# Mixer kernels from broadcast attention weights on VectorE, a re-ordered prologue, one input ring, transposed sums

## The diff under test

The kernels of the mixers are no longer TensorE products. One TensorE product per tile with a 0/1 selection (`sel`) puts each sample's attention weights on its 32 partitions; VectorE multiplies them with the mixer weights (8 per output, innermost), sums over the 8 and masks (`mixw.0` to `.2`). The bias rows come from a transposed copy of the weights times the bias table (`turned`, `product`, `rows`, `rowlow`), with 8 instead of 32 rows in each of the high and low parts; their sum over the 8 falls to the mixer product with `ones`. The prologue's steps become part of the engines' lists: `latw.0` stands between `hidden.1` and `logits`, `latw.1` behind `logits`; all three mixers' kernels are made before `k0:0`. pack1, pack2 and pack3 are cut into two or three column ranges, and all loads go out on SyncE's ring in a new order. `sum0` and `sum1` are transposes, no longer products with the identity. VectorE's waits on itself use one counter, and `quantize` issues `absmax` ahead of the reciprocal. PSUM banks are written out in the list (the same round).

```diff
-P2, P2_COLS = columns(("ksel", KH * P), ("delta", C), ("dmask", BT), ("wk", KH * CONDS * C),
-                      ("bk", KH * CONDS * 2 * C), ("cwT", P), ("side", 1))
-P3, P3_COLS = columns(("qkv", Q * 3 * HE0), ("conv", SHIFTS * P), ("bqk", 2 * HE0), ("bv", HE0), ("mask", H0),
-                      ("vmask", BT), ("vsel", BT * P), ("wo", D), ("gate0", Q * NE0),
...
+P1_FIRST = P1["w1"].start
+P2_FIRST = P2["wk"].start + C * KE
+P3_PARTS = (0, P3["vmask"].start, P3["gate0"].start, P3_COLS)
...
+        weight.0 weight.1 weight.2 weight.3 weight.4 weight.5 weight.6 phase:0 gates hp:0 weight.7 weight.8 weight.9
...
-        kernels.0 y0:0 y0:1 weight.0 weight.1 latw.0 q0:0 weight.2 q0:1 soft0:0 kernels.1 wide0:0 turnp0:0 sum0:0
...
+        gelu.0 gelu.1 latw.0 attexp identb ctx latw.1 rows.0 y0:0 y0:1 rows.1 rows.2 weight.0 weight.1 q0:0 weight.2
+        q0:1 soft0:0 wide0:0 turnp0:0 sum0:0 soft0:1 weight.3 weight.4 gates phase:0 wide0:1 weight.5 weight.6
...
-        pairs.0 kernels.0 k0:0 latw.0 k0:1 soft0:0 v0:0 sum0:0 vb0:0 soft0:1 kernels.1 o0:0 x1:0 v0:1 sum0:1
...
+        soft latw.0 share mixw.0 product.0 latw.1 rowlow.0 mixw.1 product.1 product.2 rowlow.1 rowlow.2 mixw.2 k0:0
+        k0:1 soft0:0 v0:0 sum0:0 vb0:0 soft0:1 o0:0 x1:0 v0:1 sum0:1 magnitude.0 magnitude.1 vb0:1 magnitude.2
...
-        kernels.0 latw.0 mix0:0 mix0:1 qk0:0 vt0:0 qk0:1 score0:0 kernels.1 vrep0:0 turnp0:0 score0:1 val0:0 sum0:0
-        latw.1 out0:0 vt0:1 phase:0 turnp0:1 vrep0:1 conv:0 sum0:1 kernels.2 hturn:0 val0:1 out0:1 latgate:0 up.0:0
...
+        hidden.0@0 ctx@1 hidden.1@2 latw.0@3 logits@4 latw.1@5 attb@6 turned@7 mix0:0@0 mix0:1@1 qk0:0@2 vt0:0@3
+        qk0:1@4 score0:0@5 vrep0:0@6 turnp0:0@7 score0:1@0 val0:0@1 sum0:0@2 out0:0@3 vt0:1@4 phase:0@5 turnp0:1@6
+        vrep0:1@7 conv:0@0 sum0:1@1 hturn:0@2 val0:1@3 out0:1@4 latgate:0@5 up.0:0@6 phase:1@7 turnf:0@0 up.1:0@1
...
-        sp.dma_start(p1, t["pack1"]).then_inc(S["p1_in"], 16)
-        sp.dma_start(x[:, :, :], t["x"].rearrange("(i p) n -> p i n", p=P)).then_inc(S["x_in"], 16)
+        def columns_of(tile, src, lo, hi, landed):
+            sp.dma_start(tile[:, lo:hi], src[:, lo:hi]).then_inc(S[landed], 16)
+
+        columns_of(p1, t["pack1"], 0, P1_FIRST, "p1_in")
+        columns_of(p1, t["pack1"], P1_FIRST, P1_COLS, "p1_rest_in")
+        columns_of(p2, t["pack2"], 0, P2_FIRST, "p2_in")
         sp.dma_start(fc1T[:, :, :], t["fc1T"].rearrange("(k p) n -> p k n", p=P)).then_inc(S["latent_in"], 16)
         sp.dma_start(expert, t["expert"].rearrange("(k p) n -> p k n", p=P)).then_inc(S["latent_in"], 16)
+        sp.dma_start(x[:, :, :], t["x"].rearrange("(i p) n -> p i n", p=P)).then_inc(S["x_in"], 16)
+        columns_of(p2, t["pack2"], P2_FIRST, P2_COLS, "p2_rest_in")
+        for lo, hi, landed in zip(P3_PARTS, P3_PARTS[1:], ("p3_in", "p3_mid_in", "p3_rest_in")):
+            columns_of(p3, t["pack3"], lo, hi, landed)
         for k in range(BUFFERS):
             load(k)
...
+        g.memset(sel, 1.0).then_inc(S["selected"], 1)
+        pool.wait_ge(S["selected"], 1)
+        g.affine_select(out=sel, in_=sel, compare_op=ALU.is_ge, fill=0.0, base=0, pattern=[[1, NT * P]],
+                        channel_multiplier=-C).then_inc(S["selected"], 1)
+        pool.wait_ge(S["selected"], 2)
+        g.affine_select(out=sel, in_=sel, compare_op=ALU.is_ge, fill=0.0, base=C - 1, pattern=[[-1, NT * P]],
+                        channel_multiplier=C).then_inc(S["selected"], 1)
...
-            elif name == "pairs":
-
-                pool.wait_ge(S["p2_in"], 16)
-                pool.wait_ge(S["shares_out"], 1)
-                g.tensor_tensor(pair[n], shares.rearrange("p (h c b) -> p c h b", h=KH, c=CONDS)[:, n].unsqueeze(3)
-                                .broadcast_to([P, KH, B, C]),
-                                p2[:, P2["delta"]].unsqueeze(1).unsqueeze(1).broadcast_to([P, KH, B, C]), ALU.mult)\
-                    .then_inc(S["paired"], 1)
...
-        act.dma_start(p2, t["pack2"]).then_inc(S["p2_in"], 16)
-        act.dma_start(p3[:, :], t["pack3"]).then_inc(S["p3_in"], 16)
...
+            elif name == "rows":
+                after(act, S, "product", i, n)
+                copy(rows[:, n, :], product[n]).then_inc(S["rows_high"], 1)
...
-            v.reciprocal(scale, peak).then_inc(S["inverted_peak"], 1)
             r = (0, 3) if which == "1" else (3, 4)
             v.tensor_scalar(small[:, i, 12 + r[0]:12 + r[1]], dequant[:, r[0]:r[1]], peak, None, ALU.mult)\
                 .then_inc(S["absmax" + which], 1)
-            inverted[0] += 1
-            dve.wait_ge(S["inverted_peak"], inverted[0])
+            done(v.reciprocal(scale, peak))
             done(v.tensor_scalar(scale, scale, QB, None, ALU.mult))
-            v.tensor_scalar(src, src, scale, MAGIC, ALU.mult, ALU.add).then_inc(S["rounded" + which], 1)
...
+            if name == "soft":
+                dve.wait_ge(S["p1_rest_in"], 16)
+                dve.wait_ge(S["logits"], 1)
+                v.tensor_tensor(att, bank("logits", 0)[0:B, 0:CONDS * KE], p1[0:B, P1["b2"]], ALU.add)\
+                    .then_inc(S["raised"], 1)
+                dve.wait_ge(S["raised"], 1)
+                done(v.tensor_reduce(att_max, att3, AX_X, ALU.max))
+                v.tensor_tensor(att3, att3, spread(att_max), ALU.subtract).then_inc(S["below"], 1)
+            elif name == "share":
+                dve.wait_ge(S["exped"], 1)
+                done(v.tensor_reduce(att_sum, att3, AX_X, ALU.add))
+                done(v.reciprocal(att_sum, att_sum))
+                v.tensor_tensor(att3, att3, spread(att_sum), ALU.mult).then_inc(S["shared"], 1)
+                dve.wait_ge(S["shared"], 1)
+
+                v.tensor_copy(att2.rearrange("b (c d k) -> b c d k", c=CONDS, d=2)[:, :, :, 0:KE],
+                              att3.unsqueeze(2).broadcast_to([B, CONDS, 2, KE])).then_inc(S["doubled"], 1)
+            elif name == "mixw":
+
+                dve.wait_ge(S["p2_rest_in" if n else "p2_in"], 16)
+                dve.wait_ge(S["attb"], 1)
+                wk = p2[:, P2["wk"]].rearrange("p (c m) -> p c m", c=CONDS)[:, n, :]
+                done(v.tensor_tensor(
+                    weighted.rearrange("p (i o k) -> p i o k", i=NT, k=KE),
+                    wk.rearrange("p (o k) -> p o k", k=KE).unsqueeze(1).broadcast_to([P, NT, C, KE]),
+                    bank("attb", 0)[:, 0:NT * CONDS * KE].rearrange("p (i c k) -> p c i k", i=NT, c=CONDS)[:, n]
+                    .unsqueeze(2).broadcast_to([P, NT, C, KE]), ALU.mult))
+                done(v.tensor_reduce(agg, weighted.rearrange("p (m k) -> p m k", k=KE), AX_X, ALU.add))
+                v.tensor_tensor(mix[:, n, :, :, :], agg.rearrange("p (i o) -> p i o", i=NT)
+                                .unsqueeze(2).broadcast_to([P, NT, BT, C]),
+                                p2[:, P2["dmask"]].unsqueeze(1).unsqueeze(3).broadcast_to([P, NT, BT, C]), ALU.mult)\
+                    .then_inc(S["mixw"], 1)
+            elif name == "product":
+
+                dve.wait_ge(S["turned"], 1)
                 dve.wait_ge(S["p2_in"], 16)
-                dve.wait_ge(S["shares_out"], 1)
-                v.tensor_tensor(pair[n], shares.rearrange("p (h c b) -> p c h b", h=KH, c=CONDS)[:, n].unsqueeze(3)
-                                .broadcast_to([P, KH, B, C]),
-                                p2[:, P2["delta"]].unsqueeze(1).unsqueeze(1).broadcast_to([P, KH, B, C]), ALU.mult)\
-                    .then_inc(S["first_paired"], 1)
-            elif name == "kernels":
+                v.tensor_tensor(
+                    product[n].rearrange("r (b o) -> r b o", b=B),
+                    bank("turned", 0)[0:PAIR, n * B:(n + 1) * B].unsqueeze(2).broadcast_to([PAIR, B, C]),
+                    p2[0:PAIR, P2["bias"]].rearrange("r (c o) -> r c o", c=CONDS)[:, n].unsqueeze(1)
+                    .broadcast_to([PAIR, B, C]), ALU.mult).then_inc(S["product"], 1)
+            elif name == "rowlow":
                 after(dve, S, "rows_high", i, n)
-
-                v.tensor_tensor(mix[:, n, :, :, :], bank(name, i, n)[:, 0:NT * C].rearrange("p (i o) -> p i o", i=NT)
-                                .unsqueeze(2).broadcast_to([P, NT, BT, C]),
-                                p2[:, P2["dmask"]].unsqueeze(1).unsqueeze(3).broadcast_to([P, NT, BT, C]), ALU.mult)
-
-                v.tensor_tensor(rows[C:2 * C, n, :], bank(name, i, n)[C:2 * C, TOKENS:2 * TOKENS],
-                                f32(rows[C:2 * C, n, :]), ALU.subtract).then_inc(S["rows_low"], 1)
+                v.tensor_tensor(rows[C:PAIR, n, :], product[n][C:PAIR, :], f32(rows[C:PAIR, n, :]), ALU.subtract)\
+                    .then_inc(S["rows_low"], 1)
...
+            elif name == "attb":
+
+                pe.wait_ge(S["shared"], 1)
+                pe.wait_ge(S["selected"], 3)
+                claim(name, i)
                 for k in range(NT):
-                    for h in range(KH):
```

(140 more changed lines are left out.)

203 lines of the change are left out of this document (68 added, 135 removed).

## The program it belongs to

```python
# conditional mixer: L0_cond, L1_cond, L1_cond2 (own weights each), K=8
h = gelu(embedding @ W0 + b0); h = gelu(h @ W1 + b1)
att = softmax(h @ W2 + b2)                              # (b, 8)
agg_w = einsum('bk,koi->boi', att, weight[..., 0])      # 32 x 32 kernel per sample
agg_b = att @ bias_k
out = einsum('boi,bih->boh', agg_w, x) + agg_b[:, :, None]

x = x + L0_attn(L0_cond(x))        # 8 heads of 8, softmax over 32 tokens
x = x + L0_ffn(L0_cond2(x))        # layernorm(relu(h up)^2 down + gate * h fc1 expert fc2)
x = x + L1_attn(L1_cond(x))        # layernorm, 8-bit activations, ternary weights, rope, 32 heads
x = x + L1_ffn(L1_cond2(x))        # 16 experts, top 2, silu(g) * u, down
```

## The kernel as it stood

| | |
|---|---|
| time, median of 3 (lowest to highest) | 164.38 us (164.21 to 164.52) |
| span of the profiled execution | 162.2 us (cores 159.4 to 162.2) |
| TensorE matmul / weight load busy | 133.7 us (82%) / 103.4 us (64%) |
| VectorE / ScalarE / GpSimd busy | 87.0 us (54%) / 66.9 us (41%) / 62.8 us (39%) |
| chain that ended last | PE 73%, DVE 12%, ACT 5%, DMA 4%, issue 4% |
| granted TensorE clock, core 0 | 0.989 |
| DMA | 18.09 MB, mean 111 GB/s |

### Its profile

The page is one execution under the profiler, slowest core; times in us unless marked ns, Lnnn a source line. Parts: engine busy times, 40 slices in busy tenths (PEclk is TensorE's granted clock), DMA queues, the critical chain, the costliest instruction groups (busy, mean ns, idle before and its releaser), DMA issues.

```text
span 162.2 us, 2191 instructions; the slowest of 8 cores (159.4 to 162.2 us)
## 1 busy us (share of the span) xinstructions
PE 133.7 (82%) x801; PEld 103.4 (64%) x801; DVE 87.0 (54%) x196; ACT 66.9 (41%) x139; POOL 62.8 (39%) x69
## 2 busy tenths in 40 slices
PE   0074899999999999969899463859699999999991
PEld 0063758868568757857678242448387779998780
DVE  0002120765819414988965889969947354920431
ACT  3025104445864769902692242463671242303010
POOL 4000300916599891041089536538000059640200
PEclk9999999999999999999999999599999999999999
DMA  4999999720245865000007433224100002000011
GB/s 99 262 293 294 348 315 328 253 105 18 112 137 173 219 154 185 0 2 0 0 8 204 131 113 102 68 81 174 77 4 0 0 2 69 0 0 0 0 65 65
DMA packets 6266, 18.09 MB, mean 111 GB/s; under 512 B 496, under 2 KB 752, under 8 KB 6128
## 3 DMA queue, kind: packets, MB, share of 16 engines
q1 hardware_dynamic: 5968, 15.69, 30.8%
q10 hardware_dynamic: 288, 2.27, 5.0%
HBM read 17.43 MB, written 0.52 MB: 111 GB/s over the span
## 4 chain that ended last, share of the span: by engine, by line
PE 73%; DVE 12%; ACT 5%; DMA 4%; issue 4%; DVEq 0%; ACTq 0%
PE psum L167 12%; PE psum L166 11%; PE psum L165 11%; DMA ternary<-in_pack 4%; PE psum L1015 3%; PE psum L937 3%; PE psum L928 3%; PE psum L1086 2%; PE psum L913 2%; PE psum L909 2%; PE psum L864 2%; DVE arena L777 1%; DVE psum L609 1%; PE psum L1129 1%; PE psum L949 1%
## 5 line engine op out<-in xcount | busy, mean ns | idle before, releaser
L356 POOL TENSOR_TENSOR w_low<-stage,w_high 128x512 fp32r<-128x512 f32 (+2 forms) x42 | 49.3, 1199 | 30.2 <-ACT w_high L396 30.2
L396 ACT ACTIVATE w_high<-stage 128x512 fp32r<-128x512 f32 (+2 forms) x42 | 23.1, 593 | 5.7 <-DMA stage<-in_g 3.1
L165 PE MATMUL psum<-w_high,h_split 128*128 128x448 f32 (+2 forms) x56 | 21.6, 385 | 0.0
L167 PE MATMUL psum<-w_high,h_split 128*128 128x448 f32 (+2 forms) x56 | 20.3, 363 | 0.0
L166 PE MATMUL psum<-w_low,h_split 128*128 128x448 f32 (+2 forms) x56 | 20.3, 362 | 0.0
L396 ACT ACTIVATE arena<-psum 128x512 f32<-128x512 f32 (+3 forms) x22 | 11.2, 516 | 21.6 <-PE psum L898 5.6
L390 POOL TENSOR_TENSOR arena<-arena,choice 128x448 f32<-128x448 f32 x4 | 3.7, 934 | 28.6 <-DVE choice L823 18.9
L165 PE MATMUL psum<-w_high,inner_split 128*128 128x512 f32 x30 | 11.9, 396 | 0.0
L167 PE MATMUL psum<-w_high,inner_split 128*128 128x512 f32 x30 | 11.8, 393 | 0.0
L166 PE MATMUL psum<-w_low,inner_split 128*128 128x512 f32 x30 | 11.8, 392 | 0.0
L165 PEld LDWEIGHTS psum<-w_high,h_split 128*128 128x128 f32 x56 | 10.6, 189 | 1.8 <-issue 0.7
(11 more groups left out here) (203 smaller groups left out, 283.5 us busy)
## 6 DMA issues: line engine op xcount, KB each, us to landing
bit_stage<-in_bits SPq DMA_DIRECT2D x1, 2560.0 KB, 26.0
stage<-in_up SPq DMA_DIRECT2D x4, 512.0 KB, 17.0
stage<-in_down SPq DMA_DIRECT2D x4, 512.0 KB, 3.6
stage<-in_g SPq DMA_DIRECT2D x4, 448.0 KB, 3.6
stage<-in_u SPq DMA_DIRECT2D x4, 448.0 KB, 3.5
tables<-in_pack ACTq DMA_DIRECT2D x1, 1718.0 KB, 14.9
stage<-in_d SPq DMA_DIRECT2D x3, 512.0 KB, 3.4
tables<-in_pack SPq DMA_DIRECT2D x1, 566.0 KB, 25.6
```

What stands on the lines that cost most here:

```text
L165: pe.matmul(out, lhs[0], rhs[0], start=start, stop=False)
L167: return pe.matmul(out, lhs[1], rhs[0], start=False, stop=stop)
L356: g.tensor_tensor(low, src, f32(high), ALU.subtract).then_inc(w_low, 1)
L396: copy = lambda dst, src, **k: a.activation(dst, src, ACT.Copy, **k)
```

## Expected

Bound taken: a latency chain up to the first mixer product, then TensorE almost without a gap. 164.4 - 5.7 (prologue) - 1.0 (kernel products) - 0.9 (sums) + 0.2 (added costs) = 157.0 us, range 154.3 to 160.3.

## Timing with the edit

The kernel now needs 4.8% more time.

The changed kernel takes 172.3 us (171.21 to 172.93, 4 runs) against 164.33 us for the kernel before (4 runs of the same sitting): ratio 1.0481, 95% interval 1.0438 to 1.0525. It is 8.0 us slower; forecast was 157.0 us, 7.4 us faster. Ratios here leave disturbed runs out, so they can differ a little from the quotient of two medians.

The account below looks back on a forecast made before the run.

Parts of the forecast that it names:

- the first sentence of the prediction: Whole kernel: latency chain up to the first mixer product, TensorE almost without a gap behind, prologue saving reaching the end nearly whole.
- a filled wait: Behind the first mixer product: the second kernel product filled a wait for softmax work; only 1 us of 4 counted.
- 5 us of VectorE backlog: Ahead of k0: VectorE has mixw.1, mixw.2 and rows still to do, 5 us.
- strongest way to slower: Prologue: fc1T and expert land near 16 to 17 us, mixer starts near 27, time about 167 us; slower 0.03.
- The prologue, forecast 5.7 us shorter: Start to first mixer product: the product comes at about 18.3 us against 24.05, 5.7 us earlier.
- The first weights: Prologue loads: first half of the pack (204 KB) on one ring lands at 3.8 instead of 8.0 us.
- The two hidden layers: Prologue: 1.45 us of products each, a gelu behind each, ending near 8 us.
- The first half of the latent product: Prologue: 3.0 us ahead of the logits, needing fc1T and expert at 9 us; logits and softmax end near 14.7.
- The kernel products, 1 us of 4: Behind the first mixer product: second and third kernel products, 2.0 us each, leave TensorE; 1 us of the 4 counted.
- The transposed sums, 0.45 us each: The two late sums: transposing saves about 0.45 of 1.1 us each, 0.9 together.
- pack4 taking back 0.1 us: ScalarE's gate copy: asks for pack4 some 6 us sooner while the ring delivers it as before, costing 0.1 us.
- The other 0.1, for the step order in `quantize`: In quantize: the new step order costs perhaps 0.1 us.

## Afterwards

### Why the prediction was wrong: TensorE's clock fell in the waits that the removed work had filled

**Main cause.** Forecast was 157.0 us; the changed kernel took 172.3. TensorE starts the first mixer product 3.2 us earlier (20.79, not 23.98 us) and then needs 34.2 us from there to the transpose behind the first convolution, where the kernel before needed 23.0 (47.0 less 23.98 on the slowest core of the kernel before; 55.0 less 20.79 on that of the changed one; medians of the eight cores 23.1 before and 31.9 after). That is TensorE's rate: the granted clock stood at 0.50, the 1.2 GHz level, from 18 to 22 us until 46 to 54 us on all eight cores, with the eight mixer products at 2.07 us instead of 1.16. It fell while TensorE waited 3.38 us for VectorE's kernel and bias rows.

The runs show it from both sides. With products that nothing reads (fillers) in every wait of the first attention block and nothing else changed, the clock stayed at 1.00, the stretch took 22.7 us and the kernel 163.4 us (0.9941 of before). With the wait ahead of the mixer filled only, the clock fell in the next wait and stayed low about half as long (some 14 us against 27 to 34); the stretch took 27.5 us and the kernel 171.5. So the stretch follows the time at the low rate, but that run's own time hardly does: it was 2.3 us ahead of the changed kernel at the transpose and 0.8 at the end. (With VectorE's list changed as well, so that this wait goes too, the clock fell in a wait of 2.9 us behind it, and the kernel took 167.4 us.) With nothing of the change but an idle stretch of 3.3 to 4.3 us ahead of the mixer, the kernel before took 180.3 us, 16 us more. Between the run with all waits filled and this last one the change's own work and order are ruled out as the loss.

**The step that failed** is the first sentence of the prediction: that TensorE runs almost without a gap behind the prologue, so that what the prologue saves reaches the end nearly whole. It took the durations of the old trace as fixed. They had held with the waits covered by the products between the steps: the first kernel product (3.8 us) and the first half of the latent product, fc1 x expert (3.0), ahead of the mixer; the second kernel product (2.1) and the second latent half (2.0) in the attention's softmax; the third kernel product (2.1) ahead of the transpose. The forecast even named the pieces, a filled wait and 5 us of VectorE backlog, and priced them only as time that can't be saved. The "strongest way to slower" was another: fc1T and expert arriving late on one ring. They landed at 9.8 us, near the 9 assumed, so slower, which had a chance of 0.03, came true for a reason that the forecast didn't have.

In the Trainium skill, "TensorE: Matmul & The Clock Gate", section "What's actually happening", it says that "the default state is throttled, and activity releases the throttle". The traces agree in part: 0.50 is recorded after the 3.38 us stretch, and 1.00 throughout where the waits are filled. But the release did not follow at once: with the idle stretch added to the kernel before, one core had TensorE busy for 10.00 of 10.00 us in two successive windows and the clock stayed at 0.50 in both; here the measurement decides. Applied to the waits that the edits of the lists open, it was the mechanism to ask about.

**Without the clock's fall the forecast would still have been too low.** The 163.4 us with all waits filled lie above the range (154.3 to 160.3). The terms below say where.

**The prologue, forecast 5.7 us shorter, is 3.2 shorter.** The first weights landed at 4.08 us (forecast 3.8), so that part was right, though in the old trace five other loads had been issued beside that pack by 2.2 us (pack2, pack3, x, fc1T, expert), not four. The two hidden layers ended at 9.8 us, not near 8, which cost nothing, as the expert matrix landed at 9.81. The first half of the latent product started at 9.85 us, not 9, and took 3.78 us, not 3.0; so softmax ended at 16.4, not 14.7. ScalarE's table load for Exp (1.28 us) stood behind that product's copy, from 14.29 to 15.57, though its input was ready at 14.59: about 1 us of waiting, where the old order left 0.25. From the end of softmax to the mixer came 4.4 us, not 3.6: the forecast did not list the broadcast by TensorE (0.62). Mis-sized by 2.5 us, but not what turned the sign.

**The kernel products, 1 us of 4.** Even at full clock less came: with all waits filled the stretch from the mixer to the transpose took 22.7 us (20.86 to 43.6 on one core, and the same as the median) against 23.1 before, so 0.4 of the forecast 1. Some of the 22.7 can be fillers that ran longer than the waits; that was not tried apart.

**The transposed sums, 0.45 us each.** Four transposes took 0.66 us where eight product instructions took 1.16: 0.5 for each sum, right.

**pack4 taking back 0.1 us.** Not seen: ScalarE's gate copy came at 41.7 us, pack4 had landed at 32.2 (issued 9.6, 22.6 us to landing). With all waits filled the copy came at 36.2 and pack4 some 3 us ahead of it (issued 9.2, 23.8 to landing). The other 0.1, for the step order in `quantize`, was not tried apart.

**How much of the saving survives.** With the clock kept, TensorE is 2.2 us ahead of before at the transpose (44.0 against 46.2, medians of eight cores), 1.2 us ahead near the end of layer 1's attention, and the time is 0.6% lower. Part goes where the streamed weights are waited for: on one core ScalarE stood 2.9 us for a piece of `down` until 56.9 us, and TensorE 1.0 us for ScalarE's squares. Part goes to longer clock dips between 91 and 107 us on some cores: the six cores with one dip of some 3 us ended at 157.5 to 159.4 us, the two with two dips and some 10 us at 0.50 at 161.2 and 162.1. Over all runs the cores with a mean granted clock of 0.989 ended at 158.5 us on average (30 of 88 core spans), their like in the kernel before at 160.7 (68 of 104). So a core whose clock holds keeps about 2 us of the saving; fewer cores hold it, and the time is that of the slowest. Why the dips got longer was not tried.

### What to carry to other kernels

Work that fills a wait on TensorE may be worth more than its own time. Before a product is taken off or moved ahead, list the waits it covers, and look at the granted clock and the durations of the products behind them. If several steps come off, the waits have to be closed one after another: filling the first only (171.5 us) let the clock fall at the next. A filler whose output nothing reads can be the cheapest test of this: it costs a few lines and its effect is seen in one profile, in the clock row and in the length of a product whose length at full rate is known.

### What the runs showed of the hardware that was not expected

- Coming back takes long, and varies by core. In the kernel before with the added stretch TensorE showed 10.00 us busy of 10.00 from 30 to 40 us and from 40 to 50 us at 0.50, and the clock rose only near 50 to 55 us on six cores; on core 3 it rose at 37 us and on core 6 at 31. So some 4 us of idle cost core 6 6 us and core 2 16. In the changed kernel with the second latent product moved into the gap, three cores fell at 17 to 18 us and were back by 21 to 22, during that product. What decides how long it takes, these runs do not settle.
- A fall followed on all eight cores on two waits close together, 2.01 or 2.02 us and 1.11 to 1.37 us long, with 0.64 us of products between them (the gap ahead of the mixer filled), and on a single wait of 2.87 us (VectorE's list changed). One of 2.59 us (the second latent product moved) was followed by a recorded fall on four cores of eight, and by the low rate without a record on two more.
- The clock column reads 1.00 from the start although TensorE begins at the low rate: the first latent product took 3.78 us in the changed kernel and 2.00 us for the same eight instructions later in the kernel before, both at "1.00". The 3.0 us that the forecast took for it come from an earlier place in the kernel before, and were not the full rate either. With the second latent product moved into the gap, core 5 reads 1.00 to beyond 100 us, and yet its window

```profile
30.00:40.00 10.00, 8.78 (x44) 6.86 (x47) 6.88 (x11) 2.30 (x7) 3.80 (x3) 1.00 0.31 107
```

and its timeline show the low rate:

```profile
23.24 2.07 PE L934 MATMUL psum<-mix,x 128*128 128x128 f32 x8
```

44 instructions in 10 us, and 2.07 us for the mixer's eight where the full rate gives 1.16. The Trainium skill, "TensorE: Matmul & The Clock Gate", section "Seeing it yourself", warns that the records of the clock are not to be trusted one by one; this core bears it out. The duration of one known product is the safer reading.
